# AdaLN block with gated linear attention: TensorE's tile loop rolled up, two DVE steps and one ACT step moved, one PSUM tile moved

## The chip, the core and the metric

The kernel runs on one core of a Trainium2 chip. The metric is the device time of one execution in microseconds (us). A core has the engines TensorE (PE, with its weight loads shown apart as PEld), VectorE (DVE), ScalarE (ACT), GpSimd (POOL) and SyncE (SP). They run side by side, each through its own instruction list, and wait for each other at semaphores. DMA engines move data between HBM and the core's memory. PE writes its results to PSUM, a memory in banks that DVE and ACT read.

## The reference, cut to what matters

One transformer layer over 8,192 tokens of width 512, all in float32, with modulation vectors from a small projection:

```python
h = _layernorm(x) * (1 + ca) + sa
# attention: 16 heads of 64, HID = 1024
q = x @ Wq.T;  k = x @ Wk.T;  v = x @ Wv.T
log_decay = -softplus(x @ Wd.T + bd)
k_gated = k * sigmoid(x @ Wg.T)
# per head and token: s = exp(g_t) * s + k_t^T v_t;  o_t = q_t s
out = rms_norm(o) * norm_w * sigmoid(x @ Wog.T)
x = x + ga * (out @ Wo.T)
h = _layernorm(x) * (1 + cb) + sb
x = x + gb * (sigmoid(xr @ W_r) * (relu(xk @ W_k)**2 @ W_v))   # xr, xk mix h with the row before
```

## The kernel before, in words

Three parts follow each other: the preparation of weights (to about 43 us), the attention pass (to about 2,062 us) and the output pass (the rest). The change touches the attention pass alone.

The attention pass works on 32 tiles of 256 tokens (NT = 32). Each matrix product with a weight is done in three passes over high and low parts of both operands (`three_passes`, lines 53 to 57). While PE projects tile i (`proj`), it also does the recurrence of tile j = i - 1 (`gla`), for eight pairs of heads. A tile has eight stages p = 0 to 7, one per pair:

- PE (`pe_tile`, from line 597): transposes the gated keys of pair p (line 609, into psB), projects the gate of pair p - 1 (line 55 to 57, name w_g). Ahead of the last quarter of that projection stands `ready()`: waits for DVE's and ACT's work on the pair. Then come small matmuls: `weigh_v` (line 573), the state increments (line 640), the scores (line 649) and `add_held` (line 584). Then it projects the queries (w_q) and the keys (w_k) of pair p - 1. Stage 0 projects two pieces of v instead, stage 4 four more of them. At stage 6 PE sums the decays (lines 615 and 617), and inside the key projection it turns the decays into rows (psN, line 540).
- DVE (`dve_tile`, from line 893): `kw` (line 914, reads the transposed keys), `gate_k` (line 843, makes kg, the gated keys, out of the key projection's PSUM bank), `grow_q` (line 852, makes qg), four steps on the state (line 932, mid and state), the weighing of the scores (line 937, prob), and `sum_o` (line 889, adds the two halves of the output o). Stage 6 also copies the turned decays (line 957).
- ACT (`act_tile`, from line 753): four exponentials (line 766, prob), `keep_state` (line 746, held), copies of the gate (line 720), of o (line 751) and of q (line 733). At stage 6 `turn_decay` (lines 738 and 739) makes w_new, which PE turns and which weighs the next tile's recurrence. ACT loads a function table (ACT_TABLE_LOAD) where the function changes set.
- SP (`sp_tile`, line 459): at stage 6 it writes the decay rows to HBM, at stage 7 it reads them back, spread over partitions: `spread_rows` (cum_rows, line 437) for pairs 0 to 3 and `grow_rows` (grown, line 444) for pairs 0 and 1. The others are read in later stages. POOL masks the spread rows (line 1010).

The order is written out by hand. PSUM banks and buffers are handed over by semaphores: `hold` waits for a count, `evacuated` for the reader of the bank that a projection is about to fill (two projections back). The middle 28 tiles run in a hardware loop on each engine. PE's loop (line 677) holds four tiles in its body and runs 7 times; those of the other engines hold one tile and run 28 times. The output pass has loops of one tile on every engine, 29 times.

Of the kernel before, what the change touches and what calls it, by code (L numbers as in the profile page):

```python
# [26 lines left out]
H = 16  # L27
DH = HID // H
TOK = 8192
CH = 128  # L30
NC = 2
T = NC * CH
NT = TOK // T
# [7 lines left out]
def hold(eng, sem, value):  # L41

    if isinstance(value, int) and value <= 0:
        return
    eng.wait_ge(sem, value)
# [300 lines left out]
def attention_pass(nc, t, W, norm, h_parts, next_jobs, stage, h_next, h_loaded, wmod_v, x_v, o_v, h_v, cum_v, cum_b):  # L346
    with ExitStack() as ctx:  # L347
# [38 lines left out]
        psS, psX = psB[:, :, 0, :], psB[:, 0, 2:4, :]  # L386
        psK = psB[:, :, 1, :].rearrange("p b (c d) -> p b c d", c=NC)
        psP = ps("psP", [P, 2, 4, CH])
        psO = psP[:, :, 0, :]
        psJ = [ps(f"psJ{n}", [P, 512]) for n in range(2)]  # L390
        psT = ps("psT", [P, KD, T])
        psH = psP[:, :, 3, :]
        psN = psT[0:2 * NC * H, 2, 0:CH]
        psC = psT[:, 1, NC * H:5 * NC * H]
        psM = psP[:, 1, 2, 0:KD]

# [62 lines left out]
        def sp_tile(sp, i, gla, proj, prep, opens=False):  # L459
            j = i - 1  # L460
            for p in range(NP):
                if p == 1 and not gla:
                    for m in range(2, len(MODS)):
                        load_mod(sp, m)
                if p == 1 and prep > 1:
                    sp.wait_ge(s["xT"], KD * (i + 2))
                    sp.dma_start(x[:, :, :], x_v[i + 2]).then_inc(s["x"], 16)
                if gla and p + 4 < NP:
                    spread_rows(sp, j, p + 4)
                if gla and p + 2 < NP:  # L470
                    grow_rows(sp, j, p + 2)
                if p == 7 and not gla:
                    sp.wait_ge(s["m_sum"], KD * len(MODS))
                if p == 7 and proj:
                    sp.wait_ge(s["n_rows"], 32 * (i + 1))
                    for pair in range(2):
                        spread_rows(sp, i, pair)
                        grow_rows(sp, i, pair)
                    for pair in range(2, 4):
                        spread_rows(sp, i, pair)  # L480
                if gla and (p > 0 or not opens):
                    store_o(sp, j if p else j - 1, (p - 1) % NP)
                if not proj and p == 0:
                    sp.wait_ge(s["proj"], NU * NT)
                    sp.wait_ge(s["h_kept"], 32 * NT)
                    load_w(sp, 0)
                    load_w(sp, 1)
                if not proj and p == 1:
                    load_w(sp, 2)
                if not proj and p == 7:  # L490
                    for part, h in enumerate(h_next):
                        sp.dma_start(h[:, :, :].bitcast(F32), h_v[0, :, part, :, :]).then_inc(h_loaded, 16)
                if p == 6 and proj:
                    sp.wait_ge(s["n_out"], i + 1)
                    for b in range(2):
                        sp.dma_start(cum_v[i, :, b, :, :], cum_out[:, b * DH:(b + 1) * DH]).then_inc(s["n_rows"], 16)
                if p == 0 and proj:
                    sp.wait_ge(s["h_lo"], KD * (i + 1))
                    for part, h in enumerate((h_hi, h_lo)):
                        sp.dma_start(h_v[i, :, part, :, :], h[:, :, :].bitcast(F32)).then_inc(s["h_kept"], 16)  # L500
# [43 lines left out]
        def turn_x(pe, n):  # L544
            pe.wait_ge(s["xn"], NC * (n + 1))
            hold(pe, s["hT"], KD * n)
            hold(pe, s["w_new"], n - 1)
            hold(pe, s["n_out"], n - 1)
            for k in range(KD):
                for c in range(NC):  # L550
                    last = nc.tensor.transpose(psT[:, k, c * CH:(c + 1) * CH], x[:, c, k * P:(k + 1) * P],
# [45 lines left out]
        def pe_tile(pe, i, gla, proj, prep, opens=False):  # L597
            j = i - 1
            for p in range(NP):
# [21 lines left out]

                def ready():
                    if follows:
                        o_ready(pe, n - 1)
                    kv_ready(pe, j, p)

# [33 lines left out]
                if p > 0 and proj:  # L660
                    project(i, "q", p - 1, pe)
                    if p == 6:
                        pe.wait_ge(s["w_new"], i + 1)
                    project(i, "k", p - 1, pe, p == 6)
                if p == 4 and proj:
                    for b in range(4):
# [6 lines left out]
        def _(pe):  # L673
            turn_x(pe, 0)
            pe_tile(pe, 0, False, True, 2)
            pe_tile(pe, 1, True, True, 2, True)
            with pe.Fori(0, (NT - 4) // 4) as i:
                for n in range(4):
                    pe_tile(pe, 4 * i + 2 + n, True, True, 2)
            pe_tile(pe, NT - 2, True, True, 1)  # L680
            pe_tile(pe, NT - 1, True, True, 0)
            pe_tile(pe, NT, True, False, 0)
# [70 lines left out]
        def act_tile(act, i, gla, proj, prep, opens=False):  # L753
            j = i - 1
            for p in range(NP):
                n = NP * j + p
                if p == 6 and proj and gla:
                    turn_decay(act, i)
                if gla:
                    act.wait_ge(s["mask"], n + 1)  # L760
                    hold(act, s["gla"], n - 1)
# [5 lines left out]
                                                        bias=w_cur[:, 0, c, 2 * p + h:2 * p + h + 1], scale=-1.0)  # L767
                    last.then_inc(s["e"], 1)
                    keep_state(act, j, p)
                    if p == 1:  # L770
                        copy_v(act, j, 5)
                if p > 0 and proj:
# [120 lines left out]
        def dve_tile(dve, i, gla, proj, prep, opens=False):  # L893
            j = i - 1
            for p in range(NP):
# [13 lines left out]
                if gla:  # L909
                    if p == 0:  # L910
# [5 lines left out]
                        psX.rearrange("p c (h d) -> p c h d", h=2),  # L916
                        w_cur[:, 2, :, 2 * p:2 * p + 2].unsqueeze(3).to_broadcast([P, NC, 2, DH]),
                        ALU.mult).then_inc(s["kw"], 1)
                if proj and p > 1 and p != 5:
                    gate_k(dve, i, p - 2)  # L920
                if gla:
                    grow_q(dve, j, p)
                    if not proj and p >= 3:
                        rest_w(dve, p - 3)
# [37 lines left out]
                    norm_stats(dve, i + 2)  # L962
                if p == 5 and prep > 1:
                    norm_x(dve, i + 2)
                if p == 4 and proj:
                    gate_k(dve, i, p - 1)
            if proj:
                gate_k(dve, i, NP - 2)
                dve.wait_ge(s["w_new"], i + 1)
                hold(dve, s["state"], NP * i)  # L970
                for h in range(2):
# [519 lines left out]
```

## Time and profile before

| what | value |
|---|---|
| median of 3 runs | 3363.11 us (3361.37 to 3366.83) |
| the profiled execution's own time | 3363.11 us |
| its span, first to last instruction | 3361.3 us |
| mean granted clock of PE | 0.990 of full speed |
| busy: PE, PEld, DVE, ACT, POOL | 97%, 89%, 56%, 39%, 14% |

The span is the time in the trace from the first to the last instruction; 1.8 us lie around it. Busy shares are means over the span. In lists of instructions, "L55" is line 55 of the kernel, then come engine, operation and the tiles written and read, and in brackets the idle time before the instruction with the one that ended it. "issue" there means that the engine waited for nothing that the profile shows.

### The profile page before, as it was taken

Reading aid. Unit: us, or ns where it says so; the run is one execution under the profiler, and the core shown is the slowest. Engines: PE = TensorE matmul, PEld = TensorE weight load, DVE = VectorE, ACT = ScalarE, POOL = GpSimd, SP = SyncE. Lnnn points to the kernel's source line nnn. Section 1 sums busy time; section 2 is a strip of 40 time slices with the busy share of each in tenths; the row PEclk is TensorE's granted clock in tenths of the full one; section 3 lists DMA queues with packets and bytes.
Section 4 is the critical chain, followed back from the end, with each engine's and each line's share of the span. In section 5 each row is a group of like instructions: output and inputs, shape, how many; then the busy total and the mean of one; then the engine's idle time right before and its main releaser. Section 6 shows DMA issues by size and latency. Waiting matters only on the chain. (4 is left out here: it accounts for less than half of the span.)

```text
span 3361.3 us, 99256 instructions
## 1 busy us (share of the span) xinstructions
PE 3248.8 (97%) x37253; PEld 2997.7 (89%) x37253; DVE 1878.7 (56%) x4825; ACT 1299.4 (39%) x3584; POOL 466.3 (14%) x723
## 2 busy tenths in 40 slices
PE   7999999999999999999999996999999999999998
PEld 6899899899899999999999986998889989998887
DVE  5444444444444444444444445766777677667776
ACT  3444444444444444444444444333333333333332
POOL 0111111111111111011111112211111111111110
PEclk8999999999999999999999998999999999999999
DMA  5221222222322222213222125223322222223320
GB/s 207 68 94 66 78 94 65 91 77 69 96 69 75 94 65 88 83 65 98 70 70 96 63 76 164 82 75 87 87 76 75 75 75 80 82 75 90 85 75 26
DMA packets 273353, 279.30 MB, mean 83 GB/s; under 512 B 24720, under 2 KB 221344, under 8 KB 273072
## 3 DMA queue, kind: packets, MB, share of 16 engines
q1 hardware_dynamic: 270960, 270.67, 26.4%
q8 instruction: 261, 4.28, 0.6%
q10 hardware_dynamic: 2112, 4.19, 0.4%
q14 instruction: 20, 0.16, 0.0%
HBM read 189.84 MB, written 84.93 MB: 82 GB/s over the span
## 5 line engine op out<-in xcount | busy, mean ns | idle before, releaser
L55 PE MATMUL psJ<-h_hi,w_g_hi 128*128 128x256 f32 x1024 | 321.2, 314 | 37.1 <-DVE qg L852 31.6
L55 PE MATMUL psJ<-h_hi,w_q_hi 128*128 128x256 f32 x1024 | 309.1, 302 | 3.1 <-DVE kg L843 3.1
L932 DVE SCALAR_TENSOR_TENSOR mid<-state,w_all,psB 128x64 f32<-128x64 f32 x256 | 71.7, 280 | 428.4 <-PE psB L649 353.6
L55 PE MATMUL psG<-h_hi,w_og_hi 128*128 128x256 f32 x1024 | 287.9, 281 | 8.7 <-PEq L347 4.7
L55 PE MATMUL psJ<-h_hi,w_k_hi 128*128 128x256 f32 x1024 | 288.0, 281 | 0.7 <-ACT w_new L739 0.7
L56 PE MATMUL psJ<-h_lo,w_g_hi 128*128 128x256 f32 x1024 | 286.5, 280 | 0.0
L56 PE MATMUL psJ<-h_lo,w_q_hi 128*128 128x256 f32 x1024 | 286.3, 280 | 0.0
L57 PE MATMUL psJ<-h_hi,w_q_lo 128*128 128x256 f32 x1024 | 286.0, 279 | 0.0
L57 PE MATMUL psJ<-h_hi,w_k_lo 128*128 128x256 f32 x1024 | 285.8, 279 | 0.0
L57 PE MATMUL psJ<-h_hi,w_g_lo 128*128 128x256 f32 x1024 | 285.5, 279 | 0.0
L56 PE MATMUL psJ<-h_lo,w_k_hi 128*128 128x256 f32 x1024 | 285.2, 279 | 0.0
L56 PE MATMUL psG<-h_lo,w_og_hi 128*128 128x256 f32 x1024 | 284.9, 278 | 0.0
L57 PE MATMUL psG<-h_hi,w_og_lo 128*128 128x256 f32 x1024 | 284.7, 278 | 0.0
L766 ACT ACTIVATE prob<-cum_rows,w_cur 128x64 f32<-128x64 f32 x1024 | 272.3, 342 | 7.6 <-issue 4.8
L55 PE MATMUL psJ<-w_v_hi,h_hi 128*128 128x264 f32 (+1 forms) x768 | 253.7, 330 | 0.2 <-DVE kg L843 0.2
L55 PEld LDWEIGHTS psJ<-h_hi,w_g_hi 128*128 128x128 f32 x1024 | 193.0, 188 | 62.3 <-issue 44.3
L57 PE MATMUL psJ<-w_v_hi,h_lo 128*128 128x264 f32 (+1 forms) x768 | 247.3, 322 | 0.0
L56 PE MATMUL psJ<-w_v_lo,h_hi 128*128 128x264 f32 (+1 forms) x768 | 246.7, 321 | 0.0
L720 ACT ACTIVATE gate<-psJ 128x256 f32<-128x256 f32 x256 | 98.0, 383 | 313.1 <-PE psJ L57 313.1
L1227 ACT ACTIVATE og<-psG 128x512 f32<-128x512 f32 x128 | 76.5, 598 | 357.3 <-PE psG L57 357.3
L914 DVE TENSOR_TENSOR kw<-psB,w_cur 128x256 f32<-128x256 f32 x256 | 108.2, 422 | 189.4 <-PE psB L609 184.0
L55 PEld LDWEIGHTS psJ<-h_hi,w_q_hi 128*128 128x128 f32 x1024 | 194.0, 189 | 18.3 <-DVE kg L843 3.7
(238 smaller groups left out, 9505.1 us busy)
## 6 DMA issues: line engine op xcount, KB each, us to landing
cum_rows<-cum_dram SPq DMA_DIRECT2D x512, 64.0 KB, 3.8
grown<-cum_dram SPq DMA_DIRECT2D x256, 128.0 KB
o_dram<-o SPq DMA_DIRECT2D x256, 128.0 KB, 2.3
o_cols<-o_dram SPq DMA_DIRECT2D x128, 256.0 KB, 5.0
an_norm_x<-in_L_attn_x_dram SPq DMA_DIRECT2D x32, 512.0 KB, 6.4
h_dram<-h_hi SPq DMA_DIRECT2D x32, 512.0 KB, 2.8
h_dram<-h_lo SPq DMA_DIRECT2D x32, 512.0 KB, 4.5
h_hi<-h_dram SPq DMA_DIRECT2D x32, 512.0 KB, 3.9
```

What stands on the lines that cost most here:

```text
L55: nc.tensor.matmul(out, w_hi, x_hi, start=first, stop=False)
L56: nc.tensor.matmul(out, w_hi, x_lo, start=False, stop=False)
L57: return nc.tensor.matmul(out, w_lo, x_hi, start=False, stop=last)
L720: nc.scalar.activation(gate[:, b % 2, :], psJ[USES.index(("g", b)) % 2][:, 0:T], ACT.Tanh, scale=0.5).then_inc(s["by_act"], 1)
L766: last = nc.scalar.activation(prob[:, p % 2, 2 * h + c, :], rows_of(p)[:, h, c * DH:(c + 1) * DH], ACT.Exp, bias=w_cur[:, 0, c, 2 * p + h: ...
L914: nc.vector.tensor_tensor(kw[:, :, :].rearrange("p c (h d) -> p c h d", h=2), psX.rearrange("p c (h d) -> p c h d", h=2), w_cur[:, 2, :, 2 ...
L932: nc.vector.scalar_tensor_tensor(out=into, in0=mid[:, p % 2, m - 1, :] if m else state[:, p, :], scalar=w_all[:, c, b, p:p + 1], in1=psK[: ...
L1227: nc.scalar.activation(og[:, n % 2, :, :], psG[n % 2][:, :].rearrange("p (b t) -> p b t", b=2), ACT.Sigmoid).then_inc(s["sg"], 1)
```

## The change

Seven edits, all in the attention pass:

1. PE's loop over the middle tiles has one tile in its body and runs 28 times, where four tiles ran 7 times.
2. DVE's `gate_k` for pair p - 1 stands at the end of stage p. Before, it stood in stage p + 1 behind `kw` (pairs 3, 6 and 7 stood where they stand now).
3. ACT's `turn_decay` at stage 6 stands behind the exponentials and `keep_state`, not ahead of them.
4. psN, the turned decays, lies in the first bank of psP, beside `weigh_v`'s output psO, and no longer in psT.
5. So `turn_x` (transposes of x into psT) waits for `n_out` no longer; `ready()` at stage 7 does.
6. At stage 6 PE waits for `o`, that is for DVE's `sum_o` of the same stage, ahead of the key projection.
7. SP's stage 7 issues the spreads of pairs 0 to 3 first and then the two grown reads.

```diff
-        psO = psP[:, :, 0, :]
+        psO, psN = psP[:, :, 0, :], psP[0:2 * NC * H, 0, 1, :]
-        psN = psT[0:2 * NC * H, 2, 0:CH]
...
+                    for pair in range(4):
+                        spread_rows(sp, i, pair)
                     for pair in range(2):
-                        spread_rows(sp, i, pair)
                         grow_rows(sp, i, pair)
-                    for pair in range(2, 4):
-                        spread_rows(sp, i, pair)
...
-            hold(pe, s["n_out"], n - 1)
...
                     if follows:
+                        if p == 7 and proj:
+                            pe.wait_ge(s["n_out"], i + 1)
                         o_ready(pe, n - 1)
...
                     if p == 6:
                         pe.wait_ge(s["w_new"], i + 1)
+                        if gla:
+                            hold(pe, s["o"], n)
                     project(i, "k", p - 1, pe, p == 6)
...
-            with pe.Fori(0, (NT - 4) // 4) as i:
-                for n in range(4):
-                    pe_tile(pe, 4 * i + 2 + n, True, True, 2)
+            with pe.Fori(2, NT - 2) as i:
+                pe_tile(pe, i, True, True, 2)
...
-                if p == 6 and proj and gla:
-                    turn_decay(act, i)
...
                     keep_state(act, j, p)
+                    if p == 6 and proj:
+                        turn_decay(act, i)
...
-                if proj and p > 1 and p != 5:
-                    gate_k(dve, i, p - 2)
-                if gla:
                     grow_q(dve, j, p)
...
-                if p == 4 and proj:
+                if p > 0 and proj:
                     gate_k(dve, i, p - 1)
             if proj:
-                gate_k(dve, i, NP - 2)
                 dve.wait_ge(s["w_new"], i + 1)
```

DVE, stage 3 of a tile before, between two rows of `sum_o`: the gated keys (kg) stand behind kw.

```order
L914 TENSOR_TENSOR kw<-psB,w_cur 128x256 [waits a_inc,a_kT]
L843 SCALAR_TENSOR_TENSOR kg<-gate,psJ 128x256 [waits a_score,a_proj,a_by_act]
L852 TENSOR_TENSOR qg<-q,grown 128x256 [waits a_gla,a_grow1,a_by_act]
L932 SCALAR_TENSOR_TENSOR mid<-state,w_all,psB 128x64 [waits a_held,a_score]
L932 SCALAR_TENSOR_TENSOR mid<-mid,w_all,psB 128x64 [waits a_mid] x2
L932 SCALAR_TENSOR_TENSOR state<-mid,w_all,psB 128x64 [waits a_mid]
L937 TENSOR_TENSOR prob<-prob,psB 128x256 [waits a_e]
L889 TENSOR_TENSOR o<-o,psP 128x256 [waits a_o_part]
```

The same place in the changed kernel:

```order
L843 SCALAR_TENSOR_TENSOR kg<-gate,psJ 128x256 [waits a_score,a_proj,a_by_act]
L914 TENSOR_TENSOR kw<-psB,w_cur 128x256 [waits a_inc,a_kT]
L852 TENSOR_TENSOR qg<-q,grown 128x256 [waits a_gla,a_grow1,a_by_act]
L929 SCALAR_TENSOR_TENSOR mid<-state,w_all,psB 128x64 [waits a_held,a_score]
L929 SCALAR_TENSOR_TENSOR mid<-mid,w_all,psB 128x64 [waits a_mid] x2
L929 SCALAR_TENSOR_TENSOR state<-mid,w_all,psB 128x64 [waits a_mid]
L934 TENSOR_TENSOR prob<-prob,psB 128x256 [waits a_e]
L889 TENSOR_TENSOR o<-o,psP 128x256 [waits a_o_part]
```

kg has moved from behind kw to ahead of it; it is the same instruction for the same pair.

ACT, from the end of stage 5 into stage 6 of a loop tile, before:

```order
L733 COPY q<-psJ 128x256
L738 ACTIVATE w_new<-psT 128x32
L739 ACT_TABLE_LOAD
L739 ACTIVATE w_new<-psT 128x128
L760 REGISTER_ALU
L766 ACTIVATE prob<-cum_rows,w_cur 128x64 x4
L746 COPY held<-state 128x64
```

And in the changed kernel:

```order
L733 COPY q<-psJ 128x256
L758 REGISTER_ALU
L764 ACT_TABLE_LOAD
L764 ACTIVATE prob<-cum_rows,w_cur 128x64 x4
L746 COPY held<-state 128x64
L738 ACTIVATE w_new<-psT 128x32
L739 ACTIVATE w_new<-psT 128x128
```

The table load goes with the first function of the stage that needs it: it now stands ahead of the exponentials, and w_new stands behind held.

PE, stage 6 of a loop tile, from the query projection into the key projection, before:

```order
L57 MATMUL psJ<-h_hi,w_q_lo 128x256
L45 REGISTER_ALU [waits a_w_new]
L55 MATMUL psJ<-h_hi,w_k_hi 128x256 [waits a_by_act]
L56 MATMUL psJ<-h_lo,w_k_hi 128x256
L57 MATMUL psJ<-h_hi,w_k_lo 128x256
L540 MATMUL psT<-c_ident,w_new 64x128
```

And in the changed kernel:

```order
L57 MATMUL psJ<-h_hi,w_q_lo 128x256
L45 REGISTER_ALU [waits a_o,a_w_new]
L55 MATMUL psJ<-h_hi,w_k_hi 128x256 [waits a_by_act]
L56 MATMUL psJ<-h_lo,w_k_hi 128x256
L57 MATMUL psJ<-h_hi,w_k_lo 128x256
L538 MATMUL psP<-c_ident,w_new 64x128
```

The wait for o is new there, and the turned decays go to psP.

## Rows read from the trace of the kernel before

**Rows 1.** The page, part 1: busy time of each engine, share, instructions.
```profile
PE 3248.8 (97%) x37253; PEld 2997.7 (89%) x37253; DVE 1878.7 (56%) x4825; ACT 1299.4 (39%) x3584; POOL 466.3 (14%) x723
```

**Rows 2.** PE's waits from 405 to 2,040 us: total us, times, longest.
```profile
PE psJ L55 <- DVE qg L852: 26.6, 51, 1.1
PE psB L609 <- issue: 13.9, 6, 2.8
```

**Rows 3.** PE in order of time (start us, us), at two tile starts.
```profile
407.05 0.28 PE L57 MATMUL psJ<-h_hi,w_k_lo 128*128 128x256 f32 x1
409.70 0.41 PE L609 MATMUL psB<-c_ident,kg 128*128 128x128 f32 x2 [2.38 <-issue]
...
470.28 0.28 PE L57 MATMUL psJ<-h_hi,w_k_lo 128*128 128x256 f32 x1
470.40 0.38 PE L609 MATMUL psB<-c_ident,kg 128*128 128x128 f32 x2
```

**Rows 4.** Two tile starts: us, busy (instructions) by engine, granted clock, DMA share, GB/s.
```profile
656.20:660.50 4.30, 4.30 (x13) 3.41 (x14) 0.98 (x2) 0.00 (x0) 1.76 (x4) 0.61 0.27 82
409.70:414.00 4.30, 4.29 (x79) 3.47 (x79) 0.91 (x3) 0.00 (x0) 1.76 (x4) 1.00 0.31 94
```

**Rows 5.** Instruction fetches (packets, MB, share): 405.4 to 651.2 us; then 2,300 to 3,300.
```profile
q8 instruction: 32, 0.52, 1.0%
...
q8 instruction: 1, 0.02, 0.0%
```

**Rows 6.** One tile of the output pass and one of attention, columns as in rows 4.
```profile
2611.40:2651.20 39.80, 39.80 (x254) 35.87 (x253) 27.82 (x54) 12.84 (x26) 6.48 (x5) 1.00 0.29 79
409.70:470.40 60.70, 59.69 (x904) 56.18 (x904) 28.37 (x93) 26.07 (x84) 6.90 (x16) 1.00 0.24 78
```

**Rows 7.** PE, stage 7: last keys, transposes, last quarter of the gate, scores, keys.
```profile
460.45 0.28 PE L57 MATMUL psJ<-h_hi,w_k_lo 128*128 128x256 f32 x1
460.57 0.38 PE L609 MATMUL psB<-c_ident,kg 128*128 128x128 f32 x2
...
461.87 0.36 PE L55 MATMUL psJ<-h_hi,w_g_hi 128*128 128x256 f32 x1
...
462.91 0.41 PE L649 MATMUL psB<-q,kg 64*64 64x64 f32 x16
```

**Rows 8.** DVE in the same stage 7, and its first gate after it.
```profile
460.99 0.42 DVE L914 TENSOR_TENSOR kw<-psB,w_cur 128x256 f32<-128x256 f32 x1 [0.77 <-PE psB L609]
461.33 0.41 DVE L843 SCALAR_TENSOR_TENSOR kg<-gate,psJ 128x256 f32<-128x256 f32 x1
463.39 0.28 DVE L932 SCALAR_TENSOR_TENSOR mid<-state,w_all,psB 128x64 f32<-128x64 f32 x1 [1.32 <-PE psB L649]
464.87 0.41 DVE L889 TENSOR_TENSOR o<-o,psP 128x256 f32<-128x256 f32 x1
466.51 0.42 DVE L843 SCALAR_TENSOR_TENSOR kg<-gate,psJ 128x256 f32<-128x256 f32 x1 [1.23 <-PE psJ L57]
```

**Rows 9.** Stage 6: PE's scores and first key matmul, DVE's first state step.
```profile
457.00 0.41 PE L649 MATMUL psB<-q,kg 64*64 64x64 f32 x16
...
459.05 0.28 PE L55 MATMUL psJ<-h_hi,w_k_hi 128*128 128x256 f32 x1
...
458.13 0.28 DVE L932 SCALAR_TENSOR_TENSOR mid<-state,w_all,psB 128x64 f32<-128x64 f32 x1 [2.48 <-ACT held L746]
```

**Rows 10.** Tile 0: PE waits for the gated keys. Then DVE's h_lo group, 405 to 1,885 us.
```profile
60.07 0.58 PE L55 MATMUL psJ<-h_hi,w_q_hi 128*128 128x256 f32 x1 [2.73 <-DVE kg L843]
...
L835 DVE TENSOR_TENSOR h_lo<-hT,h_hi 128x256 fp32r<-128x256 f32 x96 | 38.7, 464 | 42.6 <-ACT h_hi L702 42.6
```

**Rows 11.** SP's issues at stage 7; DVE's stage 0 that uses what they bring.
```profile
463.54 1.42 SPq L437 DMA_DIRECT2D cum_rows<-cum_dram  x2
465.21 0.56 SPq L444 DMA_DIRECT2D grown<-cum_dram  x1
...
474.46 0.28 DVE L932 SCALAR_TENSOR_TENSOR mid<-state,w_all,psB 128x64 f32<-128x64 f32 x1 [2.43 <-PE psB L649]
```

## The prediction

> **What bounds the kernel now.** I read the page's busy times first: PE is busy for 97% of the span, the next engine for 56% [rows 1]. So a microsecond counts when PE loses it, and work moved on DVE, ACT or SP counts only where PE then waits. Next I read PE's waits in the attention pass. Two lines matter: 26.6 us in 51 waits ahead of the last quarter of the gate projection, and 13.9 us in 6 waits with the releaser "issue", all ahead of the transposes that open a tile [rows 2]. The order of PE in time shows what the six are: at 409.70 us, where its loop of four tiles starts over, the last key matmul and the first transpose are 2.65 us apart; at 470.40 us, inside the loop's body, they are 0.12 us apart [rows 3]. Seven runs of the loop have six jumps back, and there are six waits. So a jump back costs PE 2.3 us of idleness (13.9 / 6), about 2.5 us from start to start.
>
> The second thing to see is the clock. After one of these stalls PE issued 13 matmuls in 4.3 us where 79 is usual, at a granted clock of 0.61 [rows 4]: it fell to the 1.2 GHz level for most of that stretch, after an idleness of 2.8 us, the longest of the six [rows 2]. That is 4.3 x (1 - 0.61) = 1.7 us of PE's time, of which I take 1.6, since the neighbouring stages are no slower. Two of the six tile starts behind a jump look like that; the one at 656 us stands in the rows. It makes 0.5 us more per jump on the mean, 3.0 us in all.
>
> The third is what a jump fetches. From one jump to the next, 32 blocks of instructions arrive (0.52 MB, so 16 KB each), 8 for each tile; in 1,000 us of the output pass, whose PE loop holds one tile and jumps back every 40 us, a single block arrives [rows 5]. So that loop's code stays in place, and there is no stall at its jumps. An output tile has 254 matmuls, an attention tile 904 [rows 6]: the one body is known to stay, four attention tiles are known not to, and the new body of one attention tile lies between them.
>
> **Part 1: the loop (edit 1).** 28 runs have 27 jumps back, 21 more than now. If the body does not stay, each costs what it costs now: 21 x 3.0 = 63 us. Bounds: 21 x 2.5 = 52 us if the clock never falls, 21 x 4.1 = 86 us if it falls each time (2.5 + 1.6). If the body does stay, all stalls go: 6 x 3.0 = 18 us less than now. I take +63. The new body is 904 / 254 = 3.6 times the one that stays, and it draws some 8 blocks of its own: its first block would have to be kept while all the others come in, and no row shows PE keeping more than a body of some 2 blocks (8 / 3.6).
>
> The Trainium skill ("Runtime: NRT & Kernel Launch", section on instruction fetch mechanics) says two things that pull apart here: PE's instruction memory holds 2,048 instructions, and a taken branch breaks the sequential prefetch when its target is outside a window of two blocks. By the second every jump over 8 blocks stalls, and the sum is the one above; by the first a body of about 1,900 instructions would just fit, and the sum would be that of rival B below. The same section gives a block 256 instructions; four tiles of some 1,900 would then be 29.7 blocks, and the trace's 32 are two more, so that fetching runs on past the end of the body, which speaks against a fit. The output pass shows a jump without a fetch; no run here yet shows the size at which it ends.
>
> **Part 2: the gate ahead of kw (edit 2).** At stage 7, kw ends at 461.41 (460.99 + 0.42) and PE's last quarter starts at 461.87, 0.46 us later [rows 7, 8]. Its undisturbed time would be about 461.83, so PE already stands at kw's heels: the chain transposes, kw, `ready()` is as long as the three quarters of projection beside it. At a stage where kw is plainly late the distance is the same 0.46 us. Now kg goes first. It can start 0.03 us after the last key matmul's end (466.20 + 0.28 = 466.48, kg at 466.51 [rows 8], the matmul being the like of the one in [rows 7]), here at 460.76; the next DVE instruction follows 0.34 us behind (460.99 to 461.33 [rows 8]), so kw at 461.10 instead of 460.99: 0.11 us later, and PE with it. That holds at stages 2, 3, 4 and 7. At stages 1 and 5 nothing goes ahead of kw that did not before; at stage 6 the decay sums give PE half a microsecond of cover, at stage 0 the order is as it was. 4 x 0.11 x 31 tiles = 13.6 us. Bounds: 0, if PE's own slack takes it, and 4 x 0.34 x 31 = 42 us, if kw came a whole instruction later.
>
> **Part 3: the wait for o (edits 3 to 6).** At stage 6 PE now waits for `sum_o` ahead of the key projection. Queued behind it are that projection, the turned decays, the copy to cum_out, SP's write and everything of the next tile. Before, DVE started its state steps late there, at 458.13, for held, which stood behind `turn_decay` and its table load [rows 9]; edit 3 takes that away (ACT idles before, so the load and the exponentials fit ahead). Then the stage runs as stage 7 does: scores at 462.91, state step at 463.39, `sum_o` at 464.87 until 465.28, so 2.37 us from scores to end [rows 7, 8]. From stage 6's scores at 457.00 that gives 459.37, and PE would have started the keys at 459.05 [rows 9]. With a way from DVE to PE of 0.2 to 0.46 us (the 0.46 of part 2 holds another wait behind it) PE resumes at 459.75 by a middle value of 0.38: 0.7 us lost, in 31 tiles 21.7 us. Bounds: 0.5 x 31 = 16 and 0.8 x 31 = 25 us; without edit 3 it would be 0.67 us more each (458.13 against 457.46). The `n_out` wait at stage 7 comes over 2 us behind the copy it asks for, and `turn_x` never waited for it: nothing for both. The PSUM move itself: nothing, with bounds of 0 and, if DVE's read slowed `weigh_v` in the same bank, nothing again, since the waits keep them apart.
>
> **Part 4: SP's order (edit 7).** Two spreads take 1.42 us to issue, one grown read 0.56 [rows 11]. With the spreads first, grown for pair 0 is issued at about 463.5 + 4 x 1.5 = 469.5 rather than 465.2, and it moved for about 3 us after a start of 1.3, so it lands near 474. `grow_q` of pair 0 waits for it, and all of DVE behind it. The first state step, which waits for PE's scores, started at 474.46 [rows 11], so grown hides just in time, and behind a jump there are 2.5 us more. Nothing; bounds 0 and 1 us x 31, past DVE's slack.
>
> **Small gains.** In tile 0 the gate for pair 0 stands behind a modulation sum, and PE waits 2.73 us for it [rows 10]; at the end of stage 1 it goes first: -2.7 us. h_lo takes 464 ns on the mean against the 0.42 us of its like, 96 x 0.044 = 4 us in 24 tiles [rows 8, 10], where POOL's mask runs beside it; behind a jump PE's stage 0 is later than the mask, so that goes: -4 us (0 to -8).
>
> **Sum.** The profiled execution took 3363.11 us, which is the median too (its span is 3361.3). 3363.1 + 63 + 13.6 + 21.7 - 2.7 - 4 = 3454.7, forecast 3454 us, 2.7% slower. Its own range is 3430 to 3478: the low ends of parts 1 and 3 with half of part 2, and the clock falling at two thirds of the jumps.
>
> **Rivals.** A: the body does not stay, but DVE's moves hide. For it: the margins are a tenth of a microsecond, read from one instruction's pitch. Against it: the same 0.46 us at every stage where kw decides. 3363.1 + 63 - 6.7 = 3419 us.
>
> B: the body stays. For it: the output pass, where no jump stalls. Against it: 8 blocks are four times what is seen to stay. 3363.1 - 18 + 13.6 + 21.7 - 2.7 = 3378 us.
>
> C, the other side: the body stays and what that saves outweighs DVE. The place is the 27 tile starts, the price -18 - 2.7 = -20.7 us against the 35.3 us of parts 2 and 3. It decides if those cost under 20.7 / 31 = 0.67 us per tile; with a way from `sum_o` to PE of 0.2 us and no delay of kw they cost 0.5, and the time is 3363.1 - 20.7 + 15.5 = 3358; with `sum_o` earlier than I think, down to 3342.
>
> **How the numbers follow.** Forecast 77%, A 8%, B 12%, C 3%. The forecast's own range holds some 85% of its case, 65 of 100. To reach 8 in 10 the range must go down over A and B: 3374 to 3476. Differences under 0.2% (7 us) can't be told from none here. Forecast, A and B are all slower; C gives faster 3%, same 2% with the edge of B; slower 95%.
>
> **What would show it.** PE's waits for "issue" ahead of the first transpose: 27 for this theory, with some 63 us in all, none for B. Fetched blocks: two or more for each attention tile if a jump misses, none from the second run of the loop on for B. PE's wait ahead of the key projection at stage 6, released by DVE's `sum_o`: about 31 times 0.6 us. At stages 2, 3, 4 and 7, kw 0.53 us behind the first transpose and not 0.42. State steps of stage 6 released by the scores and not by held. No wait of DVE's first state step for grown. The forecast is wrong if the jumps are short or absent, or if PE waits at a place that stands nowhere above.

## The result, and the profile after

The changed kernel takes 3451.92 us (median; 3449.19 to 3459.34) against 3362.63 us for the kernel before on the same chip: 1.0265 of its time, 95% interval 1.0251 to 1.0277. It is 2.7% slower; the forecast was 3454 us, the range 3374 to 3476. The profiled execution took 3447.54 us, 84.4 more than the profiled one of before. The sum had come to 91.6 more.

The total was hit, but not every term. SP's order was priced at nothing and takes 17 to 19 us of idleness off the jumps; the rolled loop by itself costs more than its upper bound; and how often the clock falls behind a jump differs from kernel to kernel far more than I had allowed. The experiments show how much of this cancelled.

PE's waits in the changed kernel (waiting engine, tile and line, releaser: total us, times, longest), over the whole execution:

```profile
PE psB L606 <- issue: 54.1, 26, 2.6
PE psJ L55 <- DVE qg L852: 30.5, 63, 0.5
PE psJ L55 <- DVE o L889: 10.9, 28, 0.4
```

The first answers to the second line of [rows 2]: L606 is the transpose that was L609. 26 of the 27 jumps are listed with it. The third is new: it is the added wait for `sum_o`. These go with the page's busy times and the fetches of the same kernel between 405 and 2,120 us (packets, MB, share):

```profile
PE 3288.3 (95%) x37253; PEld 3015.9 (88%) x37253; DVE 1888.0 (55%) x4825; ACT 1308.6 (38%) x3584; POOL 463.8 (13%) x723
...
q8 instruction: 234, 3.83, 1.0%
```

PE has the same 37,253 matmuls as in [rows 1] and is busy for 39.5 us more: a slower clock makes matmuls longer, and the first part of each wait is counted as the matmul that ran before it. So busy time says little here, and the lost time must be looked for by places. 234 blocks in the stretch's 26 tiles are 9 for every tile, more than the 8 of [rows 5]: the body is fetched anew in each run of the loop, with something beyond its end.

PE in order of time at one tile start, then three stretches of 4.3 us, each right behind a jump (us, busy and instructions of PE, PEld, DVE, ACT, POOL, granted clock, DMA share, GB/s):

```profile
413.69 0.28 PE L57 MATMUL psJ<-h_hi,w_k_lo 128*128 128x256 f32 x1
415.99 0.30 PE L606 MATMUL psB<-c_ident,kg 128*128 128x128 f32 x1 [2.03 <-issue]
...
415.99:420.30 4.31, 4.31 (x14) 3.37 (x14) 0.85 (x2) 0.00 (x0) 0.46 (x1) 0.62 0.26 72
482.11:486.41 4.30, 4.30 (x14) 3.47 (x14) 0.85 (x2) 0.00 (x0) 0.39 (x1) 0.63 0.25 72
547.98:552.28 4.30, 4.30 (x79) 3.46 (x80) 1.06 (x3) 0.00 (x0) 0.54 (x1) 1.00 0.25 72
```

This is the picture of [rows 3, 4] at each tile. After the first two jumps PE issues 14 matmuls where it issues 79 after the third: the clock fell to its 1.2 GHz level in part of the stretch, and the stage took 9.5 us and not 7.9. Over the whole attention pass it fell behind 8 of the 27 jumps. Note the idleness ahead of them: 2.02 us with a fall (first), 2.30 us without (third).

Stage 6 and the start of stage 7 of the tile before, PE first and then DVE:

```profile
401.33 0.28 PE L57 MATMUL psJ<-h_hi,w_q_lo 128*128 128x256 f32 x1
401.97 0.38 PE L55 MATMUL psJ<-h_hi,w_k_hi 128*128 128x256 f32 x1 [0.36 <-DVE o L889]
...
403.60 0.38 PE L606 MATMUL psB<-c_ident,kg 128*128 128x128 f32 x2
...
399.84 0.28 DVE L929 SCALAR_TENSOR_TENSOR mid<-state,w_all,psB 128x64 f32<-128x64 f32 x1 [1.87 <-PE psB L648]
401.32 0.41 DVE L889 TENSOR_TENSOR o<-o,psP 128x256 f32<-128x256 f32 x1
...
403.80 0.42 DVE L843 SCALAR_TENSOR_TENSOR kg<-gate,psJ 128x256 f32<-128x256 f32 x1 [0.68 <-PE psJ L57]
404.14 0.42 DVE L914 TENSOR_TENSOR kw<-psB,w_cur 128x256 f32<-128x256 f32 x1
```

The first key matmul starts 0.64 us behind the one before it, where 0.12 is the pitch, and 0.24 us after `sum_o` ended (401.32 + 0.41 = 401.73). DVE's first state step is released by the scores, no more by held [rows 9]. At stage 7, kw stands 0.54 us behind the transpose (403.60 to 404.14), where it stood 0.42 behind it [rows 7, 8].

**Where the 84.4 us are.** I measured each tile start and each stage in both traces: the gap from PE's last matmul before a jump to its first behind it, the length of the stage that follows, and the length of all stages. The "excess" of a jump is its gap less the pitch of 0.12 us, plus what stage 0 takes over 7.9 us.

| term | forecast | measured |
|---|---|---|
| jumps: 27 x 2.78 - 6 x 3.10 | +63 | +56.5 |
| gate ahead of kw: stages 2, 3, 4 and 7, 31 tiles | +13.6 | +18.8 |
| wait for o: stage 6, 31 tiles | +21.7 | +20.3 |
| tile 0, from its first gate projection on | -2.7 | -5.0 |
| h_lo beside POOL's mask: stage 1, 31 tiles | -4 | -3.1 |
| before tile 0 and from the end of the attention pass on | 0 | -2.6 |
| sum | +91.6 | +84.9 |

The measured column adds up whole stretches of the two traces, so it takes in what was not forecast: in tile 0 the clock fell behind the wait of 2.73 us in the kernel before, and no more when that wait was gone; the last row stands for parts that no edit touches. Against the span's 84.5 us, 0.4 us is left over by rounding.

### The profile page after: what moved, and what is told of

It is laid out like the page before. It is cut to its first block and busy times, and to the rows that moved or that the text cites. A ratio compares the mean times of both kernels' runs of the same rounds, so it can differ in the third digit from the quotient of the medians.

```text
span 3445.8 us, 99642 instructions
## 1 busy us (share of the span) xinstructions
PE 3288.3 (95%) x37253; PEld 3015.9 (88%) x37253; DVE 1888.0 (55%) x4825; ACT 1308.6 (38%) x3584; POOL 463.8 (13%) x723
## 5 line engine op out<-in xcount | busy, mean ns | idle before, releaser
L843 DVE SCALAR_TENSOR_TENSOR kg<-gate,psJ 128x256 f32<-128x256 f32 x256 | 107.8, 421 | 292.2 <-PE psJ L57 260.6
L751 ACT COPY o<-psP 128x256 f32<-128x256 f32 x256 | 95.1, 372 | 337.1 <-PE psP L581 333.8
```

What stands on the lines that cost most here:

```text
L751: nc.scalar.copy(o[:, p % 2, :, :], psH).then_inc(s["o_part"], 1)
L843: nc.vector.scalar_tensor_tensor(out=kg[:, b, :], in0=gate[:, b % 2, :], scalar=1.0, in1=psJ[USES.index(("k", b)) % 2][:, 0:T], op0=ALU.ad ...
```

## The experiments

Every kernel is one edit away from the kernel before, from the changed one or from another experiment. Times are medians; each ratio is against the kernel before, on the same chip. Experiments on different chips are compared by these ratios too. Gaps, stages and falls of the clock come from one profiled execution of each kernel.

**1. The loop alone.** The kernel before with edit 1 only:

```diff
-            with pe.Fori(0, (NT - 4) // 4) as i:
-                for n in range(4):
-                    pe_tile(pe, 4 * i + 2 + n, True, True, 2)
+            with pe.Fori(2, NT - 2) as i:
+                pe_tile(pe, i, True, True, 2)
```

> The kernel before with edit 1 alone: PE's loop of one tile, 28 times. If the jumps back are what the larger part of the loss comes from (theory), 21 more of them at 3.0 us give 63 us less some 4 us of h_lo: 3420 us, with 26 or 27 waits for issue ahead of the first transpose, and 9 instruction blocks fetched per tile. If the loss lies in DVE's and PE's order (rival), the time is that of before, 3363 us.

Measured: 3458.42 us, 1.0273 [1.0258, 1.0288]. That is 92 us slower, where 57 were expected, and outside the 52 to 86 that the prediction gave to this edit. The loop alone costs as much as all seven edits together (1.0265 [1.0251, 1.0277]). PE's waits, then three stretches behind jumps (columns as above):

```profile
PE psB L609 <- issue: 74.0, 27, 3.4
...
421.21:425.50 4.29, 4.29 (x14) 3.50 (x14) 0.76 (x2) 0.00 (x0) 2.10 (x5) 0.62 0.35 108
486.51:490.80 4.29, 4.29 (x14) 3.35 (x14) 0.76 (x2) 0.00 (x0) 1.60 (x4) 0.67 0.27 83
551.53:555.83 4.30, 4.30 (x12) 3.43 (x13) 0.76 (x2) 0.00 (x0) 1.44 (x3) 0.50 0.26 80
```

74.0 / 27 = 2.74 us of idleness for each jump, against 13.9 / 6 = 2.3 in [rows 2]; and the clock falls behind 23 of 27 jumps, where I had counted on one in three. So the loop has two prices, the idleness and the clock, and both are higher here than in the kernel before and in the changed one.

**2. All but the loop.** The changed kernel with the loop of four tiles (experiment 1's diff turned round).

> The changed kernel with PE's loop as before (four tiles, 7 times), edits 2 to 7 kept. Theory: 13.6 us of kw behind the gate, 21.7 us of the wait for o, less 2.7 us in tile 0: 3396 us. Rival, that the waits hide and the jumps explain it all: 3363 us. With the run of edit 1 alone it shows whether the two parts add up to the 89 us measured, or share something.

Measured: 3393.68 us, 1.0085 [1.007, 1.01]: 28 us slower, as parts 2 and 3 had it. In its profile stage 6 takes 7.11 us, and stages 2, 3, 4 and 7 take 0.10, 0.14, 0.11 and 0.17 us more on the mean, 16 us in 31 tiles. PE's waits from 405 to 2,120 us:

```profile
PE psB L606 <- issue: 12.7, 6, 2.4
PE psJ L55 <- DVE o L890: 9.4, 24, 0.4
```

Experiments 1 and 2 together are +92 and +28, the change is +89. Something in edits 2 to 7 makes the jumps some 31 us cheaper.

**3. No loop on PE.** The kernel before with the 28 middle tiles written out.

```diff
-            with pe.Fori(0, (NT - 4) // 4) as i:
-                for n in range(4):
-                    pe_tile(pe, 4 * i + 2 + n, True, True, 2)
+            for n in range(2, NT - 2):
+                pe_tile(pe, n, True, True, 2)
```

> The kernel before with PE's 28 middle tiles written out, no loop and no jump on PE. Theory: the six stalls go, 6 x 3.0 = 18 us, 3345 us, no wait for issue ahead of a tile's first transpose. Rival: the stall is not of the jump but of fetching as such, and code read straight on stalls somewhere else: 3363 us or more.

Measured: 3347.97 us, 0.9948 [0.9934, 0.9962], 18 us faster. Six jumps at 3.0 us are 18: the price read in the kernel before holds for its own jumps. No wait for "issue" is left at the transposes, and the clock does not fall in the tiles that the loop ran.

**4. The wait for o undone.** The changed kernel without edits 4 to 6; of the diff, the wait itself:

```diff
-                        if gla:
-                            hold(pe, s["o"], n)
```

> The changed kernel with edits 4 to 6 undone: the turned decays back in psT, no wait for o at stage 6. Theory: stage 6 loses the 0.67 us by which it is longer in the changed kernel's trace (7.11 against 6.44 us), 31 times, 21 us: 3431 us. Rival: the wait only takes time that PE would lose at stage 7 anyway: 3452 us.

Measured: 3442.28 us, 1.0234 [1.0217, 1.0252], 10 us less than the changed kernel, half of the 21 expected. In the profile stage 6 falls from 7.11 to 6.44 us, 20 us in 31 tiles, as forecast. But now the clock falls behind 17 jumps and not 8; with a gap 0.16 us longer the excess per jump is 3.45 us and not 2.78, and 27 x 0.67 = 18 us come back. The profiled executions show the balance: 3442.28 against 3447.54. So what an edit saves in a stage says what the stage gains, and the clock behind the jumps adds or takes as much again.

**5. The gate back behind kw.** The changed kernel without edit 2:

```diff
+                if proj and p > 1 and p != 5:
+                    gate_k(dve, i, p - 2)
                 if gla:
                     grow_q(dve, j, p)
...
-                if p > 0 and proj:
+                if p == 4 and proj:
                     gate_k(dve, i, p - 1)
             if proj:
+                gate_k(dve, i, NP - 2)
```

> The changed kernel with edit 2 undone, the gate behind kw again. Theory: 0.11 us at each of four stages in 31 tiles, 13.6 us, less the 2.7 us of tile 0 that come back: 3441 us. Rival: a tenth of a microsecond is lost in PE's own slack, 3452 us, or 3455 with tile 0.

Measured: 3448.81 us, 1.0248 [1.0231, 1.0264]: 3 us less than the changed kernel, and the intervals of the two overlap. In the profile the four stages are 20 us shorter than in the changed kernel, again with more clock: 13 falls, an excess of 3.25 per jump, 27 x 0.47 = 12.7 us; and tile 0 with what stands ahead of it is 5.9 us longer. Part 2 is therefore seen in the stages of the profiles (16 us in experiment 2, 19 and 20 us with the changed kernel), and not as a difference of medians.

**6. The decays first.** The changed kernel without edit 3, `turn_decay` ahead of the exponentials and held:

```diff
+                if p == 6 and proj and gla:
+                    turn_decay(act, i)
...
                     keep_state(act, j, p)
-                    if p == 6 and proj:
-                        turn_decay(act, i)
```

> The changed kernel with edit 3 undone: turn_decay and its table load ahead of the exponentials. Theory: DVE's state steps of stage 6 then wait for held again, sum_o comes 0.67 us later and PE's wait for o grows by as much, 31 times: 3473 us, with that wait near 32 us in all instead of 10.9. Rival: w_new made earlier is what counts, and the time stays at 3452 us.

Measured: 3468.22 us, 1.0307 [1.0291, 1.0323], 16 us slower than the changed kernel. From its waits (405 to 2,120 us) and from PE at stage 6:

```profile
PE psJ L55 <- DVE o L889: 24.9, 24, 1.1
...
404.47 0.38 PE L55 MATMUL psJ<-h_hi,w_k_hi 128*128 128x256 f32 x1 [1.05 <-DVE o L889]
```

The wait for o grows from 0.4 to 1.0 us and stage 6 from 7.11 to 7.76 us: 0.65 where 0.67 was worked out from held [rows 9]. Edit 3 is what keeps the new wait short.

**7. SP's order undone.** The changed kernel without edit 7. Two theories stood against each other: that it matters at the jumps, where SP's transfers and the fetch meet, and that it is nothing.

```diff
-                    for pair in range(4):
+                    for pair in range(2):
                         spread_rows(sp, i, pair)
-                    for pair in range(2):
                         grow_rows(sp, i, pair)
+                    for pair in range(2, 4):
+                        spread_rows(sp, i, pair)
```

> The changed kernel with edit 7 undone: SP interleaves grown reads and spreads as before. New theory, from the run of edit 1 alone: the first grown read then moves at the moment PE jumps back, the 16 KB block of instructions takes 2.2 us instead of 0.95, PE idles 0.7 us longer at each of 27 jumps and its clock falls behind most of them: 27 x 1.5 = 40 us more, 3490 us. Rival (the prediction's part 4): SP's order costs nothing either way, 3452 us.

Measured: 3457.28 us, 1.0272 [1.0256, 1.0287]; 5 us slower than the changed kernel, where 38 had been expected, and the intervals of the two overlap. Its waits:

```profile
PE psB L607 <- issue: 70.7, 27, 3.1
```

The idleness did come back: 70.7 us against the 54.1 of the changed kernel, near experiment 1's 74.0. The clock did not follow: it fell behind 4 jumps. The expectation had the idleness right and took the clock to go with it.

**8. The loop and SP's order.** The kernel before with edits 1 and 7, the same question asked from the other side.

> The kernel before with edits 1 and 7: PE's loop of one tile, and SP's spreads ahead of the grown reads. If SP's order shortens the fetch behind a jump (0.95 instead of 1.8 us for the block, 0.5 us less idle time at each of 27 jumps), this run is 13 us under edit 1 alone (3458 us) with the same number of clock falls, 3445 us, and 27 to 37 us further down, 3410 to 3420, if the falls (23 of 27 jumps with edit 1 alone) become as rare as in the changed kernel (8). Rival: SP's order does nothing, 3458 us.

Measured: 3424.81 us, 1.0187 [1.0174, 1.0201]. Edit 7 takes 33.6 us off experiment 1, or 29 us by the two ratios, which come from different chips.

```profile
PE psB L608 <- issue: 55.1, 27, 2.7
```

Idleness falls from 74.0 to 55.1 us (19 us), and the clock falls behind 11 jumps and not 23, at some 1.6 us each (19 us more); by the excess per jump it is 27 x (4.33 - 2.94) = 37.5 us, and the profiled executions are 34.6 us apart.

Five kernels with their jumps, means of the profiled executions (us; "block took" is the duration of the first block's packets behind a jump, "landed to PE" the time from their end to the start of PE's first matmul behind the jump; "1 KB beside it" is how many engines' worth of 1 KB packets moved during it on the mean):

| kernel | jumps | gap | block took | landed to PE | 1 KB beside it | falls | excess |
|---|---|---|---|---|---|---|---|
| before | 6 | 2.59 | 1.29 | 1.70 | 1.85 | 2 | 3.10 |
| loop alone (1) | 27 | 3.02 | 1.82 | 1.71 | 1.90 | 23 | 4.33 |
| changed, SP's old order (7) | 27 | 2.90 | 1.70 | 1.70 | 2.16 | 4 | 3.07 |
| loop and SP's new order (8) | 27 | 2.32 | 1.00 | 1.71 | 0.03 | 11 | 2.94 |
| changed | 27 | 2.34 | 0.98 | 1.70 | 0.69 | 8 | 2.78 |

With the old order the first block takes 0.7 to 0.8 us longer to arrive, and the gap is 0.6 to 0.7 us longer. Both pairs differ in edit 7 alone, so that edit is the cause of the shorter gap. And PE resumes 1.63 to 1.80 us after the block has landed at every single jump of these five kernels, whether the block took 0.9 or 2.8 us: it is this block that PE waits for. That the block is slow for its company in the DMA engines (packets of 1 KB, the size of grown's among others') was not isolated by a run of its own, and that column alone does not order the kernels: 0.69 and 0.03 go with the same 1 us.

**9 and 10. Where a body stops fitting.** The output pass, whose loop of one tile never stalls, with three and with four tiles in its body (1,569 and 2,092 PE instructions), all else as before:

```diff
-            with pe.Fori(2, NT - 1) as i:
-                pe_tile(pe, i, True, True, True)
+            with pe.Fori(0, 9) as i:
+                for n in range(3):
+                    pe_tile(pe, 3 * i + 2 + n, True, True, True)
+            for n in range(29, NT - 1):
+                pe_tile(pe, n, True, True, True)
```

> The kernel before with the output pass's PE loop holding three tiles (9 times) and the last two written out. Its body has three times the 523 PE instructions of an output tile, 1,569, against the 1,911 of one attention tile. If PE keeps a body of that size, no instruction block arrives during this loop and the time is that of before, 3362 us. If only the small body stays, each of 8 jumps fetches and stalls: 21 us more, 3385 us, with some 7 blocks for each 119 us.

Measured with three tiles: 3364.01 us, 1.0002 [0.9993, 1.0011]. Not one block is fetched while the loop runs. That body stays. Its attention pass is that of the kernel before, and yet in the profiled execution (3371.48 us, the slowest of ten) the clock fell behind six of its six jumps, where the kernel before had two and experiment 10 has one. So such a count is one draw. The large differences between kernels hold over all their executions, by PE's mean granted clock: 0.976 to 0.979 for the loop alone, 0.982 to 0.984 for experiment 4, 0.984 to 0.987 for 5 and 8, 0.985 to 0.989 for the changed kernel, 0.987 to 0.990 for experiment 7.

> The same with four output tiles in the body (7 times), 2,092 instructions, more than one attention tile has. Every theory by which the size of the body decides has 6 jumps that fetch and stall: 16 us more, 3378 us, and blocks arriving all along. The rival, that the stall belongs to the attention pass and its DMA traffic and not to the size: none, 3362 us.

Measured with four tiles: 3368.83 us, 1.0025 [1.0015, 1.0034]. Blocks fetched from 2,300 to 3,200 us, and PE's waits at the loop's first transpose:

```profile
q8 instruction: 55, 0.90, 0.4%
...
PE psT L1128 <- issue: 0.9, 2, 0.4
```

[Rows 5] has one block in 1,000 us; here it is 55 in 900. So 2,092 instructions don't stay, and the attention body's 1,911 (9 blocks a tile in the changed kernel) don't either, while 1,569 do. The fetch was forecast rightly and its price was not: the jumps cost PE 0.15 to 0.6 us each and not 2.3. (These come to 2 us; the median is 7 us over the kernel before, and the other 5 were not found.) The two traces show where the difference lies. The first matmul follows the landing of its block by 1.6 to 1.7 us here too, but the block sets out 2.2 to 2.3 us before PE's last matmul ahead of the jump starts, where in the attention pass it is 0.3 to 0.5 us on the mean. So PE has work left while the block travels. Why the block is asked for so much earlier was not tried.

**11. A better version: loop written out, one DVE step moved.** Experiment 3, with two DVE instructions of stage 5 (zt, line 903, which wait for ACT) placed behind kw and not ahead of it:

```diff
-                if p == 5 and proj:
-                    dve.wait_ge(s["by_act"], act_done(i, ("v", 3)))
...
+                if p == 5 and proj:
+                    dve.wait_ge(s["by_act"], act_done(i, ("v", 3)))
...
                 if proj and p > 1 and p != 5:
                     gate_k(dve, i, p - 2)
```

> As the run without PE's loop, and in stage 5 DVE's two steps on zt stand behind kw instead of ahead of it. If PE's last quarter of the gate projection starts 0.46 us behind kw's end wherever it comes late (theory), stage 5 gains up to 0.65 us in 31 tiles, 14 to 20 us: 3328 us. Rival: the wait there is for something else (scores, qg, ACT's copy of v), and the time stays at that of the run without the loop, 3345 us.

Measured: 3325.54 us, 0.9881 [0.9865, 0.9898]. Stage 5 went from 6.48 to 5.86 us on the mean, 19 us in 31 tiles; the medians are 22 us apart. The two profiled executions are only 7 us apart (the fastest of experiment 3 and the slowest of this one), since stages 1 and 7 took 7.5 us more.

**12. The wait for kw after the gate's last quarter.** Experiment 11, with PE's waits for kw, the state, q and v (`kv_ready`) taken out of the projection and put behind `weigh_v`, just ahead of the matmuls that need them:

```diff
                     if follows:
                         o_ready(pe, n - 1)
-                    kv_ready(pe, j, p)
...
                     if follows:
                         weigh_v(pe, (p - 1) % NP)
+                    kv_ready(pe, j, p)
```

> As the run with zt behind kw and no loop on PE (3325 us), and PE's waits for kw, state, q and v stand behind weigh_v instead of ahead of the last quarter of the gate projection. If kw's lateness is what PE waits for at stage 1 (0.65 us) and by hundredths at the others (theory of part 2), the quarter and weigh_v now run in that time: 0.5 to 0.7 us a tile, 15 to 22 us, 3307 us. Rival: a wait between small matmuls lets PE's queue run dry, some 0.3 us at each of 8 stages, 3400 us.

Measured: 3277.73 us (3275.59 to 3279.16), 0.9749 [0.9736, 0.9762]. It is 2.5% faster than the kernel before and 5% faster than the changed one. The gain over experiment 11 is 48 us (44 by the two ratios, from different chips), where 15 to 22 were expected. PE's first wait in experiment 11 and in experiment 12:

```profile
PE psJ L55 <- DVE qg L851: 12.6, 30, 0.9
```

```profile
PE psJ L55 <- DVE h_lo L834: 7.4, 15, 2.6
```

The listed waits at this place are gone. By stages, stage 1 is 0.71 us shorter, 22 us in all, which is what the expectation counted. Stages 2 to 5 are 0.15 to 0.19 us shorter each, 21 us, and stage 7 is 0.36 shorter, 11 us; stage 6 is the same. In all 54 us, beside 56 between the two profiled executions. What stages 2 to 5 gave stands in no list of waits. PE at the last quarter of the gate's projection in experiment 11, first at a stage 6, then at the stage 7 behind it:

```profile
451.92 0.28 PE L57 MATMUL psJ<-h_hi,w_g_lo 128*128 128x256 f32 x1
452.03 0.28 PE L55 MATMUL psJ<-h_hi,w_g_hi 128*128 128x256 f32 x1
...
457.70 0.28 PE L57 MATMUL psJ<-h_hi,w_g_lo 128*128 128x256 f32 x1
457.95 0.36 PE L55 MATMUL psJ<-h_hi,w_g_hi 128*128 128x256 f32 x1
458.15 0.28 PE L56 MATMUL psJ<-h_lo,w_g_hi 128*128 128x256 f32 x1
```

and at the stage 7 in experiment 12:

```profile
464.06 0.28 PE L57 MATMUL psJ<-h_hi,w_g_lo 128*128 128x256 f32 x1
464.17 0.28 PE L55 MATMUL psJ<-h_hi,w_g_hi 128*128 128x256 f32 x1
```

The same four waits stand at both places of experiment 11. At stage 6, where kw had ended 1.06 us before, they cost nothing: the pitch is 0.11 us, as without them. At the other stages the quarter starts 0.47 us behind kw's end (median of 27 tiles), as in the kernel before, and there the pitch is 0.16 us on the median and 0.25 in the rows shown. No idleness stands beside it, because the matmul before is counted as busy until 457.98. The matmul after such a stop also takes longer to its successor (0.20 us, 457.95 to 458.15, where 0.12 is the pitch). So it is kw's lateness by hundredths, and the restart behind it, that cost 0.13 us at each of stages 2 to 5, and not the waits as such. What else shrank at stage 7 was not followed.

## Why the prediction was right, and where it was not

- **The body does not stay.** Right, for the reason given: 9 blocks a tile, and a stall at each of 27 jumps. The Trainium skill ("Runtime: NRT & Kernel Launch", section on instruction fetch mechanics) has 2,048 instructions of PE memory and stalls for branches beyond a window of two blocks. The runs lie between its two rules: 1,569 instructions, some six of its 256-instruction blocks, stay without a fetch, against the window; 1,911 do not stay, though they are under 2,048. Fetching past the end of the body, as the prediction read it from the 32 blocks of [rows 5], fits both.
- **Part 1, the price of a jump.** 56.5 us for 63 in the changed kernel, within the bounds. But the 3.0 us per jump was taken as a property of the jump, and it is not one. The loop alone costs 92 us, above the upper bound of 86: gaps of 3.02 us and falls of the clock behind 23 of 27 jumps. The two of six falls ([rows 4] shows one) were too few to price 27 with: in experiments 9 and 10, with the same attention pass, the clock fell behind six of six and one of six.
- **Part 4, SP's order at nothing.** This is the step that failed. I asked only who waits for what SP's transfers bring (grown), and not what else the DMA engines carry at that moment: PE's own instructions. Edit 7 takes 19 us of idleness off the rolled loop (74.0 to 55.1) and 17 off the changed kernel (70.7 to 54.1), since the block that PE waits for takes 1.0 us instead of 1.7 or 1.8. Beside the loop alone it is worth 29 to 34 us, with the clock; in the changed kernel 5 us, because the version with the old order had 4 falls and not 8.
- **How the errors cancelled.** The forecast took 2.5 us from start to start for each jump and one fall in three jumps. The changed kernel has 2.34 and 8 of 27. With SP's order at nothing, the prediction should hold for the changed kernel without edit 7 too, and its 3457 us (experiment 7) are 3 us off: gaps of 2.90 us, 0.4 x 27 = 11 us more than forecast, and 4 falls instead of 9, some 8 us less. In the loop alone, gaps little longer (3.02 us) met 23 falls, and 34 us more were lost at the jumps. What in edits 2 to 6 makes the falls so rare is not shown. The number of falls was met by luck: nothing in the trace of before told 4 or 8 from 23.
- **Grown just in time.** I forecast that grown hides just in time. DVE waits for it, here from 405 to 2,120 us (columns as for PE's waits):

```profile
DVE qg L852 <- DMA grown<-cum_dram: 38.5, 25, 2.7
```

PE shows no loss by it: behind a jump where the clock holds, stage 0 takes 8.05 us on the mean in both kernels. The bound of 1 us x 31 was not reached.
- **Part 2.** The delay of PE's last quarter is the one forecast: it stands 1.31 us behind the first transpose before and 1.41 or 1.42 us in the changed kernel, at all four stages (medians of 27 tiles). The whole stages grew by 0.13, 0.11, 0.15 and 0.21 us on the mean, 18.8 us for 13.6; where the rest arises was not looked for. Undone, it gives the median only 3 us.
- **Part 3.** Stage 6 takes 0.67 us more on the median, forecast 0.7, and two errors cancelled in it. `sum_o` ends 2.38 us behind the scores (forecast 2.37), but its way to PE is 0.24 us, not 0.38. And the key projection behind the wait takes 1.51 us where it took 1.39, which the sum did not have; without edits 4 to 6 it is 1.39 again (experiment 4). The role of edit 3 was priced at 0.67 and measured at 0.65. Undone, the wait gives the median 10 us and not 21.
- **Small gains.** PE's longest wait for the gated keys in tile 0 fell from 2.73 us [rows 10] to 0.4. h_lo takes 420 ns where it took 464. In the kernel before, 27 of the 96 ran beside an instruction of POOL and took 580 ns on the mean, the other 69 took 419; in the changed kernel none has POOL beside it:

```profile
L835 DVE TENSOR_TENSOR h_lo<-hT,h_hi 128x256 fp32r<-128x256 f32 x92 | 32.9, 420 | 40.9 <-ACT h_hi L702 40.9
```

- **The rivals.** A (DVE's moves hide) falls with experiments 2 and 6, B and C (the body stays) with the 9 blocks per tile.

What stays open: why the clock falls behind some jumps and not behind others. Within the changed kernel the gaps with a fall are longer (2.57 us on the mean, without one 2.24). But it is not the length of the idleness alone: the loop by itself had gaps of 3.02 us and 23 falls, the changed kernel with SP's old order 2.90 and 4, the changed kernel without its wait for o 2.50 and 17. Undoing one edit of the changed kernel gave 4, 6, 13 and 17 falls where it has 8, and so the medians do not add up while the stages do.

## What to carry to other kernels

Before rolling a loop up for smaller code, look whether fetched blocks appear for each run of a loop of that size: if they do, every jump is a stall and may take the clock down with it, and its price moves with the order of the transfers issued around it, even when their own data is not waited for. When an edit is undone and the median moves by less than its stage, read the stages and the clock apart before calling the edit harmless. And a signal that comes hundredths of a microsecond late inside a run of matmuls costs time though no wait is listed: put the wait right ahead of the instruction that needs it, and compare the pitch there with the pitch one matmul on.

## What the runs showed of the hardware that was not expected

- PE kept a loop body of 1,569 instructions for a whole loop without a fetch, and refetched bodies of 1,911 and of 2,092.
- The same missed jump cost PE 2.3 to 3.0 us in the attention pass and 0.15 to 0.6 us in the output pass.
- PE's instruction blocks travel with the data: the first block behind a jump took 0.98 us with one order of SP's transfers and 1.70 with the other. PE's first matmul came 1.6 to 1.8 us after that block had landed, at every jump of five kernels.
- The clock fell to its 1.2 GHz level after 2.02 us without a matmul in one tile and held after 2.30 in another of the same kernel; each fall cost about 1.6 us.
- Four semaphore waits ahead of a matmul cost nothing where kw had ended 1.06 us before, and 0.13 us where it had ended 0.47 us before, without a line in the list of waits. Stages 2 to 5 gave 21 us (0.6% of the kernel) this way when the waits were moved.
